# Table rows moved by two entries, rows computed first, three scatters put later, router logits in eight products

## The chip, the cores and the metric

The kernel runs on one core of a Trainium2 chip. The metric is the time of one execution on the device, in microseconds (us); a kernel is timed in several executions and their median counts. The engines of the core are TensorE (PE in the profile, with its weight loads as PEld), VectorE (DVE), ScalarE (ACT), GpSimd (POOL) and SyncE (SP). Each has its own queue of instructions and waits on semaphores for the others.

## The reference

Four residual stages over x of 4 x 512 rows of 512. The third is attention of x over a context of 4 x 1024 rows; the fourth is a mixture of experts, and around these two the change lies:

```python
router_logits = x2d @ gate_kernel                       # 2048 x 32
routing_weights = softmax(router_logits)
routing_weights, selected_experts = top_k(routing_weights, 8)
routing_weights = routing_weights / sum(routing_weights)
# rows sorted by expert, per expert: silu(x @ gate_proj) * (x @ up_proj) @ down_proj  (512 -> 192 -> 512)
# weighted by routing_weights and added over the 8 chosen experts
```

The first two stages (a decayed scan over the context, and a feed-forward with Hadamard transforms) aren't touched.

## The kernel before, in words

All large products are made of float16 halves: a value is split into hi (ScalarE) and lo (VectorE, the difference), and `three` (L1701 to L1704) issues hi x hi, hi x lo and lo x hi into one PSUM bank.

*Attention and router.* A loop written out over 16 query tiles of 128 rows (NT = 16). The router trails the attention by two tiles: `router_tile` (PE transposes), `router_hi` and `router_lo` (the halves rh, rl), `logits` (PE, 4 x `three` = 12 products of 32 columns against gkh and gkl), `logits_scale` (DVE, L1370, scales the logits on the way out of PSUM), `top8`, `top8_replace`, `select`, `selected_sum`, `routing_weights`, then `rank` (PE, three products) and `place`, which leaves in POS for each row of the tile its eight places in the HBM table `rows_by_expert`, in ascending order (L1422).

*Scatter.* GpSimd stores each tile's rows (512 values, 32 weights, the row's number) eight times, once for each column of POS: `scatter_rows` (L571 to L578), eight indirect DMAs a tile. The last three tiles (13, 14, 15) are counted by column: column w raises `s_add[w]`, and a value of LANDED = 64 says that column w of all three has landed. Before, the order of the last 24 is: tile 13 w 0 to 7; tile 14 w 0 to 3; tile 15 w 0 to 3; then w 4 to 7, tiles 14 and 15 in turn. Low columns belong to low experts, whose tiles are computed first.

*Table.* After the last tile, VectorE and three small products make a table TAB of five rows of TABLE = 168 integers in one partition of the scratch EX (L1556 to L1593). Of row tile t of the expert stage, row 0 has the expert, row 1 the number of landed weights it needs (16 for each expert, "due"), row 2 where its weights lie, row 3 its first row in `rows_by_expert`, row 4 a count for the adds. EX is handed out in order by `ex(n)`, n words of 4 bytes: TCMP 84, CE 1, CI 2, CH 1, TWK 4 x 168, TAB. So TAB begins at word 84 + 1 + 2 + 1 + 672 = 760 of EX, and EX at byte 207,232 of the partition, a multiple of 64. s_tab says that the table is ready.

*Padding.* SyncE fills each expert's list up (`pad_expert`, L500 to L505), one DMA at a time.

*Expert stage.* 159 row tiles (NTILE) of 128 rows, in order of the experts: a loop of 19 turns (LOOPS) with eight tiles written out (U = 8), then 7 tiles (REST). Each tile: transposes (PE L1964), `tile_hi` (ACT L834), `tile_lo` (DVE L1598), `tile_up` (12 products of 384 columns), `tile_silu` (ACT L838), `hidden` (DVE L1607, L1608), `hidden_transpose` (PE L1981, L1982), `hidden_hi` (ACT L842), `hidden_lo` (DVE L1603), `tile_down` (5 products, last L1992, L1993), `weigh` (DVE L1615, L1616), and an indirect DMA that adds into the output (POOL L605). PE's order in a turn is: transposes of tile t+2, hidden_transpose(t), tile_up(t+1), tile_down(t); tile_down waits for hidden_lo(t).

Each engine reads the numbers for its eight tiles from TAB into registers as the first thing of a turn, all with one instruction (TENSOR_LOAD in the trace): `load_ints` (L104) or `load_counts` (L112, which also takes a maximum of each). With i the turn's first tile:

| engine | row of TAB, first index | registers | line |
|---|---|---|---|
| PE | 2, i | 12 | L104 |
| VectorE | 0, i | 8 | L104 |
| ScalarE | 3, i + 4 | 12 | L104 |
| ScalarE | 1, i + 2 | 12 | L112 |
| GpSimd | 4, i | 8 | L112 |

ScalarE then goes on with hidden_hi(t), tile_hi(t+2), the load of tile t+6 (`load_tile`, L856: it waits for pads and buffers) and tile_silu(t+1). Ahead of the loop it loads tile 0 (after s_add[0] = 64 and the first pad), waits for s_tab, reads 12 entries with one instruction over two pieces of six (L864), and loads tiles 1 to 5, each after its own column's s_add. The last 7 tiles have loads of their own: 7 registers on PE, VectorE and GpSimd, 1 and 5 on ScalarE.

Of the kernel before, what the change touches and what calls it, by code (L numbers as in the profile page):

```python
# [125 lines left out]
def build(nc, a_x, a_ctxT, a_ctxr, a_kv, a_mask, a_winT, a_woutT, a_cols, a_rows, a_wug, a_wdT,  # L126
          a_gk, a_exp, a_ident, a_had, a_hadf, a_tri, d_exp, d_kv, d_row, d_down, a_out):
    ctx = ExitStack()
    with ctx:
# [233 lines left out]
        def _(sp):  # L363
# [152 lines left out]
            for e in range(2 * WP):  # L516
                pad_expert(e, 16 * e)
            sp.wait_ge(s_tab, 1)

# [18 lines left out]
        def _(pool):  # L538
# [79 lines left out]
        def _(act):  # L618
# [177 lines left out]
            def router_exp(t):  # L796
                act.wait_ge(s_nb, t + 1)
                act.activation(rexp, rlog, ACT.Exp, bias=RS[:, 0:1]).then_inc(s_rex, 1)

            act.wait_ge(s_gk, 16)  # L800
            act.activation(gkh[:, :, :], gk, ACT.Copy, scale=E_S).then_inc(s_gkh, 1)

# [62 lines left out]
            rows = [act.snap(x, donate=True, min_val=0, max_val=NE * CAP + (SPARES - 1) * P) for x in entries[LEAD:]]  # L865
            due = [act.alloc_register(f"first_due{i}") for i in range(LEAD)]
            for to, of in zip(due, entries):
                act.reg_alu(to, of, 16, ALU.max)
                act.free_register(of)
            due = [act.snap(x, donate=True, min_val=16, max_val=16 * NE) for x in due]  # L870
# [36 lines left out]
        def _(dve):  # L907
# [166 lines left out]
            def tile_root_and_choose(m, n, cols, t):  # L1074

                tile_root_start(m, n, cols)
                logits_scale(t)
# [322 lines left out]
            def choose(t):  # L1400

                logits_scale(t)
                top8(t)
# [6 lines left out]
            def place_first(t):  # L1410
                dve.wait_ge(s_rkp, t + 1)
                v.tensor_tensor(RP[:, :], PS[:, 7 - (t == NT - 1), NE:2 * NE], SEL[:, :], ALU.mult).then_inc(s_rk, 1)

# [11 lines left out]
            dve.wait_ge(s_gkh, 1)  # L1425
            v.scalar_tensor_tensor(gkl[:, :, :], gk, E_S, gkh[:, :, :], ALU.mult, ALU.subtract).then_inc(s_gkl, 1)
            dve.wait_ge(s_mask, 16)
# [104 lines left out]
            root_start(1)  # L1532
            logits_scale(a)
            root_square(1, 0)
# [30 lines left out]
            dve.wait_ge(s_tq, 4)  # L1565
            v.tensor_scalar(TCMP[0:NE, :], TROW[0:NE, :], CE[0:NE, 0:1], None, ALU.is_ge).then_inc(s_tq, 1)
            dve.wait_ge(s_tp, 3)
            erow, start = PS[0:1, 2, 0:TABLE], PS[0:1, 2, TABLE:2 * TABLE]
            trow = TROW[0:1, :]
            v.tensor_scalar(TAB[:, 0, :], erow, NE - 1.0, None, ALU.min).then_inc(s_tq, 1)  # L1570
            v.tensor_scalar(TAB[:, 1, :], erow, NE - 1.0, 1.0, ALU.min, ALU.add).then_inc(s_tq, 1)
            v.scalar_tensor_tensor(TWK[:, 0, :], erow, float(LIST), trow, ALU.mult, ALU.add).then_inc(s_tq, 1)
            v.scalar_tensor_tensor(TWK[:, 2, :], trow, 1.0 - SPARES, start, ALU.add, ALU.subtract).then_inc(s_tq, 1)
            v.tensor_scalar(TCUM[:, :], PS[0:1, 2, 2 * TABLE:2 * TABLE + NE], 1.0, None, ALU.add).then_inc(s_tq, 1)
            dve.wait_ge(s_tq, 10)
            v.tensor_scalar(TAB[:, 2, :], TAB[:, 0, :], WP - 1, None, ALU.bitwise_and).then_inc(s_tq, 1)
# [9 lines left out]
            dve.wait_ge(s_tq, 19)
            v.tensor_scalar(TODD[:, :], TODD[:, :], SPARES - 1, None, ALU.bitwise_and).then_inc(s_tq, 1)
            dve.wait_ge(s_tq, 20)
            v.tensor_tensor(TAB[:, 3, :], TAB[:, 3, :], TODD[:, :], ALU.add).then_inc(s_tq, 1)
# [53 lines left out]
        def _(pe):  # L1643
# [214 lines left out]
            def logits(t):  # L1858
                last = t == NT - 1
                pe.wait_ge(s_rlo, t + 1)  # L1860
                for k in range(KC):
                    done = three(PS[:, 7 - last, 0:NE], rh[last][:, k, :], rl[last][:, k, :], gkh[:, k, :], gkl[:, k, :], k == 0, k == KC - 1)
                done.then_inc(s_lg, 1)

            def rank(t):

                pe.wait_ge(s_sel, t + 1)
                pe.wait_ge(s_ss, t + 1)
                out = PS[:, 7 - (t == NT - 1), NE:2 * NE]
                mm(out, tri[:, 0, :], SEL[:, :], start=True, stop=False)  # L1870
# [219 lines left out]
```

## Time and profile before

| | |
|---|---|
| median of 3 runs | 1503.49 us (1494.99 to 1507.39) |
| the profiled execution, its own time | 1494.65 us |
| span in the profile | 1492.9 us (1.75 us lie around it) |
| TensorE busy | 1384.7 us, 93% |
| VectorE busy | 1021.5 us, 68% |
| ScalarE busy | 505.9 us, 34% |
| GpSimd busy | 383.3 us, 26% |
| granted TensorE clock, mean | 0.978 |

Durations come from the one profiled execution. A share of busy time leaves register loads, waits and the issue of DMAs out, so ScalarE's 34% says nothing of the time its queue spends on them.

### The profile page before, as it was taken

How to read it: one execution, taken by the hardware profiler on the slowest of the kernel's cores; microseconds unless marked ns; L12 is line 12 of the kernel's file. 1: busy time of each engine (PE TensorE's matmuls, PEld its weight loads, DVE VectorE, ACT ScalarE, POOL GpSimd, SP SyncE). 2: the span in 40 equal slices, each digit the busy share in tenths (PEclk: the TensorE clock that was granted, in tenths of full speed). 3: DMA queues.
4: the chain of work that ended last, by engine and by line, in shares of the span. 5: the costliest groups of instructions: out<-in, count | busy, mean ns of one | idle time of the engine just before them, and what ended most of it. 6: DMA issues, size and time to landing. Idle time of an engine off the chain costs nothing.

```text
span 1492.9 us, 27045 instructions
## 1 busy us (share of the span) xinstructions
PE 1384.7 (93%) x7525; PEld 756.2 (51%) x7526; DVE 1021.5 (68%) x2467; ACT 505.9 (34%) x916; POOL 383.3 (26%) x313
## 2 busy tenths in 40 slices
PE   4899999999999999999998499999999998998997
PEld 2344444444444444455554265555665655565554
DVE  7879857976985656788877366666665655565664
ACT  0445543434444434422222123223332322232222
POOL 1000000000000000036667433433433444333343
PEclk9899999999999999999999699999999999999998
DMA  9976776766667787648769888888988888888785
GB/s 370 379 267 211 254 250 219 248 196 211 232 221 222 236 280 261 232 167 303 284 235 353 270 218 222 199 225 228 243 223 217 217 207 211 175 194 204 130 146 84
DMA packets 132696, 345.04 MB, mean 231 GB/s; under 512 B 15008, under 2 KB 19616, under 8 KB 125728
## 3 DMA queue, kind: packets, MB, share of 16 engines
q1 hardware_dynamic: 73488, 206.72, 41.1%
q0 software_dynamic: 34640, 85.74, 26.0%
q10 hardware_dynamic: 24512, 51.89, 11.0%
q8 instruction: 27, 0.44, 0.1%
q14 instruction: 29, 0.24, 0.1%
HBM read 192.68 MB, written 151.62 MB: 231 GB/s over the span
## 4 chain that ended last, share of the span: by engine, by line
PE 66%; DVE 13%; DMA 6%; ACTq 5%; issue 4%; ACT 3%; SPq 1%; DVEq 0%; POOLq 0%
PE PS L1702 17%; PE PS L1704 17%; PE PS L1703 17%; PE PS L1964 4%; ACTq L112 4%; DMA CST<-in_kv 2%; PE PS L1993 2%; PE PS L1992 2%; DMA split_experts<-HT 2%; DMA rows_by_expert<-X 1%; ACTq L104 1%; PE PS L1981 1%; PE PS L1982 1%; DVE HT L1148 1%; DMA X<-in_x 1%
## 5 line engine op out<-in xcount | busy, mean ns | idle before, releaser
L605 POOL DMA_INDIRECT out<-BIG,EX x159 | 247.1, 1554 | 396.6 <-issue 208.6
L1702 PE MATMUL PS<-BIG 128*128 (+1 forms) x795 | 269.5, 339 | 43.9 <-DVE BIG L1603 42.3
L1704 PE MATMUL PS<-BIG 128*128 (+1 forms) x795 | 269.5, 339 | 0.0
L1703 PE MATMUL PS<-BIG 128*128 (+1 forms) x795 | 269.4, 339 | 0.0
L1702 PE MATMUL PS<-HT,BIG 128*128 128x512 f16 (+1 forms) x512 | 194.1, 379 | 3.2 <-DVE HT L1132 1.4
L1703 PE MATMUL PS<-HT,BIG 128*128 128x512 f16 (+1 forms) x512 | 194.1, 379 | 0.0
L1704 PE MATMUL PS<-HT,BIG 128*128 128x512 f16 (+1 forms) x512 | 194.0, 379 | 0.0
L842 ACT ACTIVATE BIG<-PS 128x256 f16<-128x256 f32 x159 | 60.9, 383 | 298.4 <-PE PS L1982 209.1
L577 POOL DMA_INDIRECT rows_by_expert<-HT,POS x128 | 124.8, 975 | 99.5 <-DVE POS L1422 64.4
L1703 PE MATMUL PS<-BIG,EX 128*128 128x512 f16 (+1 forms) x376 | 143.2, 381 | 0.0
L1704 PE MATMUL PS<-BIG,EX 128*128 128x512 f16 (+1 forms) x376 | 143.2, 381 | 0.0
L1702 PE MATMUL PS<-BIG,EX 128*128 128x512 f16 (+1 forms) x376 | 143.0, 380 | 0.0
L1603 DVE TENSOR_TENSOR BIG<-PS,BIG 128x256 f16<-128x256 f32 x159 | 67.4, 424 | 94.8 <-ACT BIG L842 93.7
L1607 DVE SCALAR_TENSOR_TENSOR BIG<-PS,BIG 128x192 f32<-128x192 f32 x159 | 56.6, 356 | 100.3 <-ACT BIG L838 100.3
L1702 PEld LDWEIGHTS PS<-BIG 128*128 128x128 f16 x795 | 78.1, 98 | 92.4 <-issue 52.9
L1598 DVE SCALAR_TENSOR_TENSOR BIG<-PS,BIG 128x512 f16<-128x512 f32 x159 | 109.9, 691 | 15.8 <-ACT BIG L834 5.7
L1616 DVE TENSOR_SCALAR BIG<-PS,BIG 128x512 f32<-128x512 f32 x159 | 119.3, 751 | 0.0
L668 ACT ACTIVATE HT<-HT 128x1280 f16<-128x1280 f32 x64 | 81.2, 1268 | 95.2 <-DMA split_experts<-HT 93.9
L1964 PE MATMUL PS<-ident,BIG 128*128 128x128 f32 x636 | 98.7, 279 | 11.8 <-DMA BIG<-rows_by_expert 10.1
L569 POOL MEMSET HT<- 128x105 f32 x1 | 0.2, 185 | 422.6 <-DMA split_experts<-HT 422.6
L1704 PEld LDWEIGHTS PS<-BIG 128*128 128x128 f16 x795 | 78.3, 98 | 58.7 <-issue 1.4
L838 ACT ACTIVATE BIG<-PS 128x192 f32<-128x192 f32 x159 | 52.5, 330 | 153.4 <-PE PS L1704 153.4
(264 smaller groups left out, 2254.5 us busy)
## 6 DMA issues: line engine op xcount, KB each, us to landing
BIG<-rows_by_expert ACTq DMA_DIRECT2D x159, 280.0 KB, 4.8
HT<-in_experts SPq DMA_DIRECT2D x64, 640.0 KB, 4.7
BIG<-split_experts SPq DMA_DIRECT2D x32, 1152.0 KB, 8.4
split_experts<-HT SPq DMA_DIRECT2D x96, 320.0 KB, 2.4
CST<-in_kv SPq DMA_DIRECT2D x64, 256.0 KB, 4.8
split_context<-RT SPq DMA_DIRECT2D x64, 256.0 KB, 4.5
BIG<-split_context SPq DMA_DIRECT2D x7, 2048.0 KB, 11.4
rows_by_expert<-X SPq DMA_DIRECT2D x32, 280.0 KB, 7.8
```

What stands on the lines that cost most here:

```text
L112: eng.reg_load(loaded, table)
L577: pool.indirect_dma_start(d_row, bass.IndirectOffsetOnAxis(ap=POS[:, t % ZN, c:c + 1], axis=0), ZR[:, t % ZN, :], None).then_inc(s_ids[t % ...
L605: pool.indirect_dma_start(a_out, bass.IndirectOffsetOnAxis(ap=IDY[:, u % V:u % V + 1], axis=0), yt[u % V], None, compute_op=ALU.add).then_ ...
L668: act.activation(eoh, est[h], ACT.Copy, scale=E_S).then_inc(s_eh, 1)
L842: act.activation(eah[p], PS[:, 4, 0:2 * P], ACT.Copy).then_inc(s_ah2, 1)
L1598: v.scalar_tensor_tensor(xl[p], PS[:, p, :].rearrange("p (k n) -> p k n", n=P), H_S, xh[p], ALU.mult, ALU.subtract).then_inc(s_xl, 1)
L1603: v.tensor_tensor(eal[p], PS[:, 4, 0:2 * P], eah[p], ALU.subtract).then_inc(s_al2, 1)
L1616: v.tensor_scalar(yt[u % V], PS[:, 5 + u % 2, :], xg[u][:, bass.ds(e + D, 1)], None, ALU.mult).then_inc(s_y, 1)
L1702: mm(out, lh, rh, start=first, stop=False)
L1703: mm(out, lh, rl, start=False, stop=False)
L1704: return mm(out, ll, rh, start=False, stop=last_group)
L1964: last = nc.tensor.transpose(PS[:, u % 2, k * P:(k + 1) * P], xg[u][:, k * P:(k + 1) * P], ident[:, :])
```

## The change

- TAB's row 1 (due) is written two entries further on (DUE = 2), and read two entries further on: ScalarE's load of it begins at index i + 4 in place of i + 2. The 12 entries ahead of the loop become two loads of 8 registers, one of row 1 and one of row 3.
- Rows 1 and 3 are computed first, in 7 VectorE instructions, from one more product (`place`, bank 6) and one more column of CH, and s_tab rises to 1; the rest follows and raises it to 2. Only ScalarE's first loads go by 1; PE, SyncE and GpSimd wait for 2.
- CH is `ex(2, F16)` in place of `ex(1, F16)`, so all that comes behind it in EX, TAB too, lies one word further on.
- Of tile 13 only w 0 to 4 are scattered at first; w 5, 6 and 7 come with those of tiles 14 and 15. The number of scatters (24) stays.
- Router logits: gkh and gkl lie side by side, and for each of the four chunks one product of 64 columns (rh with both) and one of 32 (rl with gkh) are issued: 8 in place of 12. VectorE adds the two halves of 32 with one reduction in place of the scaling; the scale goes into the exponential and the negated maximum.

```diff
-        gkh = sb("gkh", [P, KC, NE], F16)
-        gkl = sb("gkl", [P, KC, NE], F16)
+        gks = sb("gks", [P, KC, 2 * NE], F16)
+        gkh, gkl = gks[:, :, 0:NE], gks[:, :, NE:2 * NE]
...
-        CH = ex(1, F16)
+        CH = ex(2, F16)
...
-            scatter_rows(NT - 3)
+            scatter_rows(NT - 3, range(5))
             for t in range(NT - 2, NT):
                 scatter_rows(t, range(4))
             for w in range(4, TOPK):
-                for t in range(NT - 2, NT):
+                for t in range(NT - 3 + (w == 4), NT):
                     scatter_rows(t, (w,))
-            pool.wait_ge(s_tab, 1)
+            pool.wait_ge(s_tab, 2)
...
             def experts_due(name, t, count):
-                return load_counts(act, name, TAB[0:1, 1, bass.ds(t, count)], 16, 16 * NE)
+                return load_counts(act, name, TAB[0:1, 1, bass.ds(t + DUE, count)], 16, 16 * NE)
...
             act.wait_ge(s_tab, 1)
-            entries = [act.alloc_register(f"first{i}") for i in range(2 * LEAD)]
-            act.reg_load(entries, TAB[0:1, 1:4:2, 0:LEAD])
+            entries = [act.alloc_register(f"first{i}") for i in range(2 * U)]
+            act.reg_load(entries[0:U], TAB[0:1, 1, 0:U])
+            act.reg_load(entries[U:], TAB[0:1, 3, 0:U])
...
-            def logits_scale(t):
+            def logits_sum(t):
                 dve.wait_ge(s_lg, t + 1)
-                v.tensor_scalar(rlog, PS[:, 7 - (t == NT - 1), 0:NE], 1.0 / (H_S * E_S), None, ALU.mult).then_inc(s_L, 1)
+                halves = PS[:, 7 - (t == NT - 1), 0:2 * NE].rearrange("p (h e) -> p e h", h=2)
+                v.reduce_sum(rlog, halves, AXX).then_inc(s_L, 1)
...
             v.tensor_copy(CH[0:NE, 0:1], CI[0:NE, 1:2]).then_inc(s_tq, 1)
+            v.tensor_scalar(CH[0:NE, 2:3], CI[0:NE, 1:2], -1.0, float(LIST), ALU.mult, ALU.add).then_inc(s_tq, 1)
...
+            v.tensor_tensor(TWK[:, 1, :], place, trow, ALU.add).then_inc(s_tq, 1)
+            v.tensor_scalar(TAB[:, 1, DUE:TABLE], erow[:, 0:TABLE - DUE], NE - 1.0, 1.0, ALU.min, ALU.add).then_inc(s_tq, 1)
+            dve.wait_ge(s_tq, 8)
+            v.tensor_scalar(TODD[:, :], TWK[:, 1, :], -float(NE * LIST), 0.0, ALU.add, ALU.max).then_inc(s_tq, 1)
+            v.tensor_scalar(TAB[:, 3, :], TWK[:, 1, :], float(NE * LIST), float(P), ALU.min, ALU.mult).then_inc(s_tq, 1)
+            dve.wait_ge(s_tq, 10)
+            v.tensor_scalar(TODD[:, :], TODD[:, :], SPARES - 1, None, ALU.bitwise_and).then_inc(s_tq, 1)
+            v.tensor_scalar(TAB[:, 1, DUE:TABLE], TAB[:, 1, DUE:TABLE], 16, None, ALU.mult).then_inc(s_tq, 1)
+            dve.wait_ge(s_tq, 12)
+            v.scalar_tensor_tensor(TAB[:, 3, :], TODD[:, :], float(P), TAB[:, 3, :], ALU.mult, ALU.add).then_inc(s_tq, 1)
+            dve.wait_ge(s_tq, 14)
+            dve.sem_inc(s_tab, 1)
...
                 for k in range(KC):
-                    done = three(PS[:, 7 - last, 0:NE], rh[last][:, k, :], rl[last][:, k, :], gkh[:, k, :], gkl[:, k, :], k == 0, k == KC - 1)
+                    mm(bank[:, 0:2 * NE], rh[last][:, k, :], gks[:, k, :], start=(k == 0), stop=False)
+                    done = mm(bank[:, 0:NE], rl[last][:, k, :], gkh[:, k, :], start=False, stop=(k == KC - 1))
...
-            pe.wait_ge(s_tq, 6)
+            pe.wait_ge(s_tq, 7)
+            mm(PS[0:1, 6, 0:TABLE], CH[0:NE, 2:3], TCMP[0:NE, :], start=True, stop=True)
```

## Rows read from the trace of the kernel before

**Rows 1.** The chain that ended last, its first line (shares of the span by line)
```profile
by line: PE PS L1702 17.0%; PE PS L1704 16.7%; PE PS L1703 16.7%; issue 4.3%; PE PS L1964 4.1%; ACTq L112 3.9%; DMA CST<-in_kv 2.3%; PE PS L1993 2.1%; PE PS L1992 2.1%; DMA split_experts<-HT 1.7%; DMA rows_by_expert<-X 1.3%; ACTq L104 1.1%;
```
**Rows 2.** Waits of PE, 845 to 1455: total us, times, longest
```profile
PE PS L1702 <- DVE BIG L1603: 41.2, 19, 3.7
```
**Rows 3.** PE's load at one turn's start, then the timeline there: start, us
```profile
L104 PEldq TENSOR_LOAD <-EX x1: 870/870/870, 877.3 to 877.3; - x1
...
878.32 0.42 PEld L1964 LDWEIGHTS PS<-ident,BIG 128*128 128x128 f32 x4 [0.34 <-issue]
...
881.67 0.38 ACT L842 ACTIVATE BIG<-PS 128x256 f16<-128x256 f32 x1 [3.91 <-issue]
...
882.66 0.39 PE L1702 MATMUL PS<-BIG 128*128 x1 [1.51 <-DVE BIG L1603]
```
**Rows 4.** An attention turn's window: length; PE, PEld, DVE, ACT, POOL busy; PEclk; DMA
```profile
692.72:705.20 12.48, 12.48 (x81) 6.90 (x80) 10.62 (x42) 3.67 (x6) 7.80 (x8) 1.00 0.77 263
```
**Rows 5.** Register loads by line, whole span: ns min/median/max
```profile
L104 PEldq TENSOR_LOAD <-EX x20: 847/956/2377, 839.8 to 1457.0; - x20
L104 DVEq TENSOR_LOAD <-EX x20: 601/631/1707, 843.5 to 1458.8; - x20
L104 ACTq TENSOR_LOAD <-EX x20: 296/800/1555, 844.0 to 1457.6; - x20
...
L112 POOLq TENSOR_LOAD <-EX x20: 572/582/2302, 829.3 to 1460.1; - x20
L112 ACTq TENSOR_LOAD <-EX x20: 1876/2807/4792, 845.7 to 1457.9; - x20
...
L864 ACTq TENSOR_LOAD <-EX x1: 3490/3490/3490, 831.5 to 831.5; - x1
```
**Rows 6.** Register loads of the last seven tiles, 1455 to 1462
```profile
L112 ACTq TENSOR_LOAD <-EX x1: 1876/1876/1876, 1457.9 to 1457.9; - x1
...
L104 PEldq TENSOR_LOAD <-EX x1: 1072/1072/1072, 1457.0 to 1457.0; - x1
```
**Rows 7.** The chain in order of time, at three turns' starts: start us, us
```profile
878.75 2.60 ACTq L112
...
909.98 2.80 ACTq L112
...
1130.75 3.97 ACTq L112
...
1165.08 2.77 ACTq L112
```
**Rows 8.** Windows around the turn at 1130, columns as in rows 4
```profile
1133.00:1136.00 3.00, 0.00 (x0) 0.00 (x0) 0.47 (x2) 0.95 (x3) 0.00 (x0) 1.00 0.87 151
1136.00:1139.00 3.00, 2.97 (x10) 1.90 (x11) 1.71 (x5) 0.22 (x1) 0.99 (x1) 0.54 0.34 99
```
**Rows 9.** Timeline of the entry (the row of 824.28 is the chain's)
```profile
818.27 0.20 DVE L1422 TENSOR_SCALAR POS<-M 128x8 int32<-128x8 f32 x1
...
823.02 0.17 DVE L1422 TENSOR_SCALAR POS<-M 128x8 int32<-128x8 f32 x1
...
824.28 2.15 DMA rows_by_expert<-X
...
827.72 0.96 POOL L577 DMA_INDIRECT rows_by_expert<-HT,POS  x1 [0.30 <-issue]
...
831.09 6.21 ACTq L856 DMA_DIRECT2D BIG<-rows_by_expert  x4
...
849.06 0.38 ACT L842 ACTIVATE BIG<-PS 128x256 f16<-128x256 f32 x1 [5.77 <-DMA rows_by_expert<-X]
```
**Rows 10.** Timeline: table and logits of the last tile
```profile
820.25 0.21 PE L1702 MATMUL PS<-gkh,HT 128*128 128x32 f16 x1 [1.41 <-DVE HT L1365]
...
820.79 0.19 DVE L1370 TENSOR_SCALAR RT<-PS 128x32 f32<-128x32 f32 x1 [0.60 <-PE PS L1704]
...
825.00 0.32 DVE L1570 TENSOR_SCALAR EX<-PS 1x168 int32<-1x168 f32 x1 [0.55 <-PE PS L1957]
```

More of the change, by code:

```diff
@@ L47 @@
 LEAD = 6
+DUE = 2
 V = U
@@ L350, in build @@
         s_pd, s_spare, s_pad, s_res = (sem(n) for n in ("pads_step", "spare_rows_stored", "expert_padded", "residual_stored"))
-        s_tp, s_tq, s_tab = sem("table_product"), sem("table_step"), sem("tables_ready")
+        s_tp, s_tq, s_tab = sem("table_product"), sem("table_step"), sem("rows_then_all_tables_ready")
         s_wl = sem("expert_landed")
@@ L517, in _ @@
                 pad_expert(e, 16 * e)
-            sp.wait_ge(s_tab, 1)
+            sp.wait_ge(s_tab, 2)
             def replace_expert(e, h):
@@ L797, in router_exp @@
                 act.wait_ge(s_nb, t + 1)
-                act.activation(rexp, rlog, ACT.Exp, bias=RS[:, 0:1]).then_inc(s_rex, 1)
+                act.activation(rexp, rlog, ACT.Exp, scale=1.0 / (H_S * E_S), bias=RS[:, 0:1]).then_inc(s_rex, 1)
             act.wait_ge(s_gk, 16)
-            act.activation(gkh[:, :, :], gk, ACT.Copy, scale=E_S).then_inc(s_gkh, 1)
+            act.activation(gkh, gk, ACT.Copy, scale=E_S).then_inc(s_gkh, 1)
             def count_keys(b):
@@ L862, in _ @@
             act.wait_ge(s_tab, 1)
-            entries = [act.alloc_register(f"first{i}") for i in range(2 * LEAD)]
-            act.reg_load(entries, TAB[0:1, 1:4:2, 0:LEAD])
-            rows = [act.snap(x, donate=True, min_val=0, max_val=NE * CAP + (SPARES - 1) * P) for x in entries[LEAD:]]
-            due = [act.alloc_register(f"first_due{i}") for i in range(LEAD)]
-            for to, of in zip(due, entries):
+            entries = [act.alloc_register(f"first{i}") for i in range(2 * U)]
+            act.reg_load(entries[0:U], TAB[0:1, 1, 0:U])
+            act.reg_load(entries[U:], TAB[0:1, 3, 0:U])
+            rows = [act.snap(x, donate=True, min_val=0, max_val=NE * CAP + (SPARES - 1) * P) for x in entries[U:]]
+            due = [act.alloc_register(f"first_due{i}") for i in range(U - DUE)]
+            for to, of in zip(due, entries[DUE:U]):
                 act.reg_alu(to, of, 16, ALU.max)
+            for of in entries[0:U]:
                 act.free_register(of)
@@ L1076, in tile_root_and_choose @@
                 tile_root_start(m, n, cols)
-                logits_scale(t)
+                logits_sum(t)
                 tile_root_half(m, cols, 0)
@@ L1400, in choose @@
             def choose(t):
-                logits_scale(t)
+                logits_sum(t)
                 top8(t)
@@ L1411, in place_first @@
                 dve.wait_ge(s_rkp, t + 1)
[L1412 removed]
+                v.tensor_tensor(RP[:, :], PS[:, 7 - (t == NT - 1), 2 * NE:3 * NE], SEL[:, :], ALU.mult).then_inc(s_rk, 1)
             def place(t):
@@ L1425, in _ @@
             dve.wait_ge(s_gkh, 1)
-            v.scalar_tensor_tensor(gkl[:, :, :], gk, E_S, gkh[:, :, :], ALU.mult, ALU.subtract).then_inc(s_gkl, 1)
+            v.scalar_tensor_tensor(gkl, gk, E_S, gkh, ALU.mult, ALU.subtract).then_inc(s_gkl, 1)
             dve.wait_ge(s_mask, 16)
@@ L1532, in _ @@
             root_start(1)
-            logits_scale(a)
+            logits_sum(a)
             root_square(1, 0)
@@ L1564, in _ @@
             v.tensor_copy(CH[0:NE, 1:2], PS[0:NE, 1, 0:1]).then_inc(s_tq, 1)
-            dve.wait_ge(s_tq, 4)
+            dve.wait_ge(s_tq, 5)
             v.tensor_scalar(TCMP[0:NE, :], TROW[0:NE, :], CE[0:NE, 0:1], None, ALU.is_ge).then_inc(s_tq, 1)
             dve.wait_ge(s_tp, 3)
-            erow, start = PS[0:1, 2, 0:TABLE], PS[0:1, 2, TABLE:2 * TABLE]
+            place, erow, start = PS[0:1, 6, 0:TABLE], PS[0:1, 2, 0:TABLE], PS[0:1, 2, TABLE:2 * TABLE]
             trow = TROW[0:1, :]
+            v.tensor_tensor(TWK[:, 1, :], place, trow, ALU.add).then_inc(s_tq, 1)
@@ L1570, in _ @@
+            v.tensor_scalar(TAB[:, 1, DUE:TABLE], TAB[:, 1, DUE:TABLE], 16, None, ALU.mult).then_inc(s_tq, 1)
[3 more added lines that the diff above has]
+            dve.sem_inc(s_tab, 1)
             v.tensor_scalar(TAB[:, 0, :], erow, NE - 1.0, None, ALU.min).then_inc(s_tq, 1)
-            v.tensor_scalar(TAB[:, 1, :], erow, NE - 1.0, 1.0, ALU.min, ALU.add).then_inc(s_tq, 1)
@@ L1572, in _ @@
-            v.scalar_tensor_tensor(TWK[:, 0, :], erow, float(LIST), trow, ALU.mult, ALU.add).then_inc(s_tq, 1)
             v.scalar_tensor_tensor(TWK[:, 2, :], trow, 1.0 - SPARES, start, ALU.add, ALU.subtract).then_inc(s_tq, 1)
             v.tensor_scalar(TCUM[:, :], PS[0:1, 2, 2 * TABLE:2 * TABLE + NE], 1.0, None, ALU.add).then_inc(s_tq, 1)
-            dve.wait_ge(s_tq, 10)
+            dve.wait_ge(s_tq, 15)
             v.tensor_scalar(TAB[:, 2, :], TAB[:, 0, :], WP - 1, None, ALU.bitwise_and).then_inc(s_tq, 1)
-            v.tensor_scalar(TAB[:, 1, :], TAB[:, 1, :], 16, None, ALU.mult).then_inc(s_tq, 1)
@@ L1578, in _ @@
-            v.tensor_tensor(TWK[:, 1, :], TWK[:, 0, :], start, ALU.subtract).then_inc(s_tq, 1)
+            dve.wait_ge(s_tq, 16)
             v.scalar_tensor_tensor(TWK[:, 3, :], erow, float(NE), TWK[:, 2, :], ALU.is_ge, ALU.mult).then_inc(s_tq, 1)
-            dve.wait_ge(s_tq, 15)
+            dve.wait_ge(s_tq, 18)
             v.tensor_scalar(TAB[:, 2, :], TAB[:, 2, :], E16, None, ALU.mult).then_inc(s_tq, 1)
-            v.tensor_scalar(TAB[:, 3, :], TWK[:, 1, :], float(NE * LIST), None, ALU.min).then_inc(s_tq, 1)
@@ L1584, in _ @@
-            v.tensor_scalar(TODD[:, :], TWK[:, 1, :], -float(NE * LIST), 0.0, ALU.add, ALU.max).then_inc(s_tq, 1)
+            dve.wait_ge(s_tq, 19)
             v.tensor_tensor(TAB[:, 4, :], TWK[:, 3, :], start, ALU.add).then_inc(s_tq, 1)
[L1586 to L1589, printed above, removed]
@@ L1590, in _ @@
             dve.wait_ge(s_tq, 21)
-            v.tensor_scalar(TAB[:, 3, :], TAB[:, 3, :], P, None, ALU.mult).then_inc(s_tq, 1)
-            dve.wait_ge(s_tq, 22)
             dve.sem_inc(s_tab, 1)
@@ L1860, in logits @@
                 pe.wait_ge(s_rlo, t + 1)
+                bank = PS[:, 7 - last, :]
                 for k in range(KC):
-                    done = three(PS[:, 7 - last, 0:NE], rh[last][:, k, :], rl[last][:, k, :], gkh[:, k, :], gkl[:, k, :], k == 0, k == KC - 1)
+                    mm(bank[:, 0:2 * NE], rh[last][:, k, :], gks[:, k, :], start=(k == 0), stop=False)
+                    done = mm(bank[:, 0:NE], rl[last][:, k, :], gkh[:, k, :], start=False, stop=(k == KC - 1))
                 done.then_inc(s_lg, 1)
@@ L1868, in rank @@
                 pe.wait_ge(s_ss, t + 1)
-                out = PS[:, 7 - (t == NT - 1), NE:2 * NE]
+                out = PS[:, 7 - (t == NT - 1), 2 * NE:3 * NE]
                 mm(out, tri[:, 0, :], SEL[:, :], start=True, stop=False)
@@ L1999, in _ @@
             tile_transpose(1, 1, 0)
-            pe.wait_ge(s_tab, 1)
+            pe.wait_ge(s_tab, 2)
             with pe.Fori(0, LOOPS) as it:
```

2 lines of the change are left out of this document (1 added, 1 removed).

## The prediction

> **What bounds the kernel now.** I read the page's busy table first: TensorE is busy for 93% of the span, so little is to be won outside it. Second the chain that ended last, by line [rows 1]: behind the products stand two lines that do no arithmetic, ScalarE's register loads at L112 (3.9%, 58 us) and L104 (1.1%, 16 us). Third the waits of PE in the expert stage [rows 2]: one wait carries all of them, tile_down for VectorE's hidden_lo (L1603), 19 times, 41.2 us together, 3.7 at most. Nineteen is the number of turns of the loop. The timeline at a turn's start says why [rows 3]: hidden_hi (L842) sat idle for 3.91 us on "issue", because ScalarE's two loads stand ahead of it in its queue; it starts at 881.67, hidden_lo follows, and PE, which ran out of work 1.51 us earlier, goes on at 882.66. So at each turn's start the sum of ScalarE's two loads decides. The rest of the stage, and the attention loop with PE at 12.48 of 12.48 us [rows 4], is bound by PE.
>
> **How long a load takes.** The rows sort the loads in two kinds [rows 5]. Fast ones: 12 registers in 0.80 us (ScalarE, row 3 of TAB) and 0.96 (PE), 8 in 0.63 and 0.58. Slow one: 12 in 2.81 (ScalarE, row 1). One register takes 0.30. The last tiles add [rows 6]: 7 registers on PE in 1.07, 5 of row 1 in 1.88. These fit one reading: about 0.23 us an access, four registers an access where the piece begins at a word divisible by four, one at a time for what is left over, and one at a time throughout where it doesn't begin so. Then 12 is 3 accesses, 8 is 2, 7 is 4 (one of four, three single), and slow 12 is 12 times 0.23, which is 2.8. Now the words: TAB begins at word 760 of EX, its rows are 168 long, both divisible by four. PE, VectorE and GpSimd begin at multiples of eight, row 3 at i + 4, all fast; row 1 begins at i + 2, slow. No reading by row or helper does as well: L112 is fast on GpSimd.
>
> **The change at the loads.** Moving row 1 by two gives it index i + 4. But CH takes one word more, so TAB begins at word 761. No row begins at a word divisible by four any longer: row 1 stays slow, and row 3, PE's, VectorE's and GpSimd's turn slow. I work out what this costs a turn:
> - Mean of the slow load: 58.2 us of the chain less 1.9 for the last one, over 19, 2.96 us; of the fast one, 16.4 less 0.3 over 19, 0.85. ScalarE's load of row 3 grows by 2.1 us. It stands whole in the chain [rows 1], so hidden_hi, hidden_lo and tile_down come 2.1 us later.
> - PE's own load grows by the same 2 us. Before, it ran from 877.3 to 878.2, and PE's next weight load was at 878.32 [rows 3], all but hidden; it will end near 880.1, and transposes and tile_up come 1.8 us later. They took until about 881.2 and will take until about 883.0, while ScalarE is through at 883.8 and tile_down can start at 884.8. So PE's delay lies under ScalarE's and adds nothing; it cuts the idle time in two, 1.8 and 1.8.
> - VectorE's load (0.6 to 1.9, begun after PE's last product) ends near 881, ahead of hidden_hi. GpSimd's grows by 1.3 in a turn of 31.2 [rows 7], and it is busy for 26% of the span; covered.
> - 19 x 2.1 = +40. Bounds: the fastest loads give 1.8 a turn, +34; if 44 single accesses of three engines in the same few us hinder each other as the slowest loads show (4.79 against 2.81), 3.3 a turn, +63. I take 40, the mean of what ran.
> - The clock. At 1130.75 the slow load took 3.97 us, PE did nothing over 1133 to 1136, and the granted clock was then 0.54, near the lower level of 1.2 GHz [rows 8]. That turn lasted 34.33 us against 31.23 [rows 7]; 1.37 is the longer load, so some 1.8 is the clock. Three turns of the 19 show such a fall, all with PE idle for over 3 us. Two shorter idles with work between should seldom do it; I add two more falls, +4, and bound it by none and by all 16 others, 16 x 1.8 = 29.
>
> **Entry of the expert stage.** Tile 15's first column was scattered at 827.72, with a pitch of 1.27, and ScalarE loaded tile 0 at 831.09 [rows 9]. With three scatters of tile 13 behind it, the column goes out 3.8 us sooner, at 823.91; its places are ready at 823.19 [rows 9], tile 14's first turn (818.8) finds its places at 818.47. The first pad landed at 826.4 [rows 9], so tile 0 is loaded at 827.3 and all to tile_up(0) comes 3.8 sooner. Late next is ScalarE: the table. It needs 7 instructions from 825.0 at 0.32 or less [rows 10] and three waits, so s_tab 1 rises near 827.5, in time. The two loads of 8 are single accesses by my reading: 16 x 0.29 (L864's rate [rows 5]) = 4.6 us in place of 3.49; it ends near 832.3, while tile_silu(0) isn't due before 838, so it is covered. s_tab 2 rises some 0.7 us later than the table did; PE and SyncE come to it much later. The first hidden_hi (849.06 [rows 9]) follows at 849.06 - 3.8 plus the longer load counted above. Bounds: 0, since around 840 the DMA engines are full, and -5. I take -3.8.
>
> **Router.** Per tile PE saves four products at the pitch of small ones (12 within 0.54 us to VectorE's start [rows 10]), 26 ns each, 0.1 us, less what 64 columns need over 32: between 0.05 and 0.1, over the 14 tiles whose logits stand in PE's full queue -1 us, bounds 0 and -2. The reduction of 64 elements stands for a scaling of 0.19; the row of 168 from PSUM takes 0.32, so 0 to +0.1, on the path only for tiles 14 and 15. Nothing.
>
> **Sum.** +40 + 4 - 3.8 - 1 = +39.2 us. On the profiled execution's 1494.65 (span 1492.9 and 1.75 around it) that is 1533.9; it lies 8.8 under the median of the runs, 1503.49, on which it is 1542.7. The runs differ by 12 us and I can't say which kind comes more often; I forecast 1542, on the median.
>
> **Rivals.**
> 1. *The width of a load doesn't hang on the word it begins at.* The slow load's registers or its place behind another load could make it slow; then the loop stays, and -3.8 - 1 remain: 1498.7. Against it: 12 registers of row 3 in 0.80 beside 12 of row 1 in 2.81 on the same engine, and five of row 1 alone that are slow too. The Trainium skill (Runtime: NRT & Kernel Launch, section Instruction fetch mechanics) states of register loads from HBM about 200 ns a register, in bulk too; by that rule no alignment would matter and this rival would be right. The trace doesn't agree for SBUF: 0.80 us for 12. Chance 0.10.
> 2. *The loads do turn fast*, because what counts is the index within a row or I have counted EX wrongly. This is the other side: at 19 turns' starts ScalarE's row 1 load falls from 2.96 to 0.85, the 41.2 us of waits [rows 2] shrink by up to 38, as PE idles 2.2 a turn. 1503.49 - 38 - 4.8 = 1461. It decides from the first turn: L112 on ScalarE near 0.8. Chance 0.07.
> 3. *The clock falls at most turns*, because two idles of 1.8 us in 6.5 act as one long one. For it: PE is idle for over half of that stretch. Against it: single idles of 1.5 left the clock at 1.00. 1542 - 4 + 16 x 1.8 = 1567. Chance 0.08.
>
> **How the numbers follow.** Forecast 0.75, rivals 0.10, 0.07 and 0.08. 1% (15 us) is about what a measurement of this kernel can tell from no change. The forecast's low end: +34, no falls, -5, -2 on 1494.65 gives 1522; +63 in place of +40 gives 1565, rival 3 gives 1567, and I go a little beyond both. So 1520 to 1573; rivals 1 and 2, 0.17 together, lie outside. Slower by over 1%: 0.75 + 0.08 and nothing of the others, 0.83; within 1%: rival 1, 0.10; faster: rival 2, 0.07.
>
> **What would show it.** TENSOR_LOAD at L104: ScalarE's median near 2.8 in place of 0.80, PE's near 2.8, VectorE's near 1.9, all of them; L112 on ScalarE unchanged, on GpSimd near 1.9. PE's wait for L1603 about 1.8 to 2 a turn, and beside it 1.8 for its own load, 19 times each. The distance of two turns near 33.3 us. Tile 0's load near 827.3. L112 on ScalarE near 0.8 would make the whole forecast wrong; loads as said with a turn of 31.2 would mean that they are hidden.

## The result, and the profile after

The changed kernel took 1536.66 us (median of 4 runs, 1531.39 to 1538.39), the kernel before, run beside it, 1500.33 (4 runs, 1494.99 to 1507.39): a ratio of 1.0233, 95% interval 1.018 to 1.0287: slower, though the interval leaves open whether by a full 2%. In the two profiled executions the span grew from 1492.9 to 1535.0 us, by 42.1. Lines of the changed kernel are a little further on: L105 and L113 are the register loads that were L104 and L112, L1610 is hidden_lo, L843 hidden_hi, L1974 the transposes.

The register loads of the changed kernel by line (ns min/median/max, first and last start), against [rows 5]:

```profile
L105 PEldq TENSOR_LOAD <-EX x20: 1780/3152/6162, 840.1 to 1498.7; - x20
L105 DVEq TENSOR_LOAD <-EX x20: 1852/2242/3948, 841.5 to 1500.5; - x20
L105 ACTq TENSOR_LOAD <-EX x20: 292/2926/4997, 842.5 to 1499.2; - x20
...
L113 POOLq TENSOR_LOAD <-EX x20: 1623/2515/4272, 830.4 to 1501.8; - x20
L113 ACTq TENSOR_LOAD <-EX x20: 1861/2610/4636, 847.6 to 1499.6; - x20
```

All that were fast are slow: ScalarE's row 3 went from 0.80 to 2.93 us, PE's from 0.96 to 3.15, VectorE's from 0.63 to 2.24, GpSimd's from 0.58 to 2.5. The one that was slow stayed so, 2.81 and 2.61. Nothing came out faster in exchange for the move of row 1.

PE's waits in the changed kernel over the turns of the loop, 870 to 1497 (total us, times, longest), and in the kernel before over 870 to 1455:

```profile
PE PS L1974 <- issue: 44.3, 18, 3.9
PE PS L1709 <- DVE BIG L1610: 25.1, 16, 3.4
```

```profile
PE PS L1702 <- DVE BIG L1603: 38.0, 18, 3.7
PE PS L1964 <- issue: 1.7, 4, 0.6
```

The wait for hidden_lo shrank, and a new one of 44.3 us stands in front of the transposes, with "issue" as its releaser: no semaphore, but PE's own queue, busy with its load. 39.7 us of waits became 69.4. One turn's start in the changed kernel's timeline, against [rows 3]:

```profile
948.93 0.65 PE L1974 MATMUL PS<-ident,BIG 128*128 128x128 f32 x4 [1.89 <-issue]
...
951.43 0.33 PE L1711 MATMUL PS<-BIG 128*128 x1
952.77 0.38 ACT L843 ACTIVATE BIG<-PS 128x256 f16<-128x256 f32 x1 [6.43 <-issue]
...
953.75 0.39 PE L1709 MATMUL PS<-BIG 128*128 x1 [1.99 <-DVE BIG L1610]
```

Where PE stood still once for 1.51 us, it stands still twice, 1.89 and 1.99; hidden_hi sat idle for 6.43 us in place of 3.91. The windows of the loop up to PE's last load (length; PE, PEld, DVE, ACT, POOL; clock; DMA), of the kernel before and then of the changed one:

```profile
870.00:1455.00 585.00, 545.27 (x3345) 342.79 (x3343) 358.48 (x874) 174.14 (x436) 225.96 (x146) 0.99 0.85 204
```

```profile
870.00:1497.00 627.00, 557.59 (x3348) 346.81 (x3347) 359.05 (x874) 174.19 (x436) 226.07 (x146) 0.97 0.81 190
```

All 42 us of the span are here. 29.7 are waits. The other 12.3 are PE's own busy time for the same products: the mean granted clock is 0.97 in place of 0.99. Two stretches, in the turns that begin at 878.0 and 1217.0:

```profile
881.50:884.70 3.20, 3.20 (x13) 1.63 (x12) 0.00 (x0) 0.00 (x0) 1.55 (x1) 0.50 1.05 131
1226.20:1229.40 3.20, 2.62 (x8) 1.41 (x9) 1.68 (x6) 0.77 (x2) 0.00 (x0) 0.50 0.36 92
```

Nine turns of this loop have such a fall of the clock to 1.2 GHz, three had one before.

This split into waits and busy time isn't yet a list of prices, since a slower PE fills a wait that would otherwise stand there. ScalarE's two loads in two turns on end, and the start of the third, show what sets the length of a turn:

```profile
L105 ACTq TENSOR_LOAD <-EX x1: 3437/3437/3437, 878.0 to 878.0; - x1
L113 ACTq TENSOR_LOAD <-EX x1: 4037/4037/4037, 881.5 to 881.5; - x1
...
L105 ACTq TENSOR_LOAD <-EX x1: 2709/2709/2709, 913.3 to 913.3; - x1
L113 ACTq TENSOR_LOAD <-EX x1: 2617/2617/2617, 916.1 to 916.1; - x1
...
L105 ACTq TENSOR_LOAD <-EX x1: 2711/2711/2711, 946.4 to 946.4; - x1
```

The first turn lasts 35.3 us and its loads 7.5, the second 33.1 and 5.3: both turns are their two loads and 27.8 us more, though the clock was at half for 3.4 us of the first. It fell between PE's two idles, and PE's slower work lay under ScalarE's loads. In both kernels it is the same 27.8 in every turn without a fall (27.6 in the last), and in the kernel before 29.4 to 29.5 in the three with one. Over the 18 turns (from one start of ScalarE's first load to the next) that begin at 877.8 (before) and 878.0 (changed), the turns grew by 41.5 us and their loads by 40.4 (74.5 to 114.8, 4.1 to 6.4 a turn). So nine falls cost only 1.1 us more than three did; four of the nine cost nothing.

At the entry, ScalarE's first two register loads in the changed kernel, and then its timeline (the loads of tiles 0 to 3, and the first hidden_hi):

```profile
L865 ACTq TENSOR_LOAD <-EX x1: 3697/3697/3697, 827.2 to 827.2; - x1
L866 ACTq TENSOR_LOAD <-EX x1: 4167/4167/4167, 830.9 to 830.9; - x1
```

```profile
826.78 10.17 ACTq L857 DMA_DIRECT2D BIG<-rows_by_expert  x4
...
850.58 0.38 ACT L843 ACTIVATE BIG<-PS 128x256 f16<-128x256 f32 x1 [9.35 <-issue]
```

Tile 0 is loaded at 826.78, 4.3 us sooner than in [rows 9], but the first hidden_hi starts at 850.58, 1.5 later than its 849.06. The chain that ended last runs through both loads, and through tile 1's load behind them in ScalarE's queue:

```profile
830.90 4.17 ACTq L866
...
835.42 4.41 DMA BIG<-rows_by_expert
```

ScalarE comes to the loop's first register loads at 842.5 in place of 844.0, and these two take 7.6 us in place of 4.6.

The router did as its step said: one turn of the attention loop of the changed kernel lasts 12.40 us, in [rows 4] it lasted 12.48, PE without a gap in both; its window in the changed kernel:

```profile
692.54:704.94 12.40, 12.40 (x77) 6.82 (x76) 10.55 (x42) 3.67 (x6) 7.81 (x8) 1.00 0.76 264
```

At the router's end little of it is to be seen: the last tile's places are computed at 822.34 in place of 823.02, and the two kernels of runs 2 and 3, which have the old router, have them at 823.29 and 824.71.

### The profile page after: what moved, and what is told of

It reads as the page before. It is cut to its first block, busy times and chain, and to the rows that moved or that the text cites. A ratio compares the mean times of both kernels' runs of the same rounds, so it can differ in the third digit from the quotient of the medians.

```text
span 1535.0 us, 26920 instructions
## 1 busy us (share of the span) xinstructions
PE 1394.8 (91%) x7462; PEld 757.6 (49%) x7463; DVE 1021.3 (67%) x2466; ACT 505.4 (33%) x916; POOL 383.3 (25%) x313
## 4 chain that ended last, share of the span: by engine, by line
PE 65%; DVE 13%; ACTq 8%; DMA 5%; issue 5%; ACT 3%; SPq 1%; DVEq 0%; POOLq 0%
PE PS L1709 17%; PE PS L1711 16%; PE PS L1710 16%; PE PS L1974 4%; ACTq L113 4%; ACTq L105 4%; DMA CST<-in_kv 2%; PE PS L2003 2%; PE PS L2002 2%; DMA split_experts<-HT 2%; PE PS L1991 1%; PE PS L1992 1%; DVE HT L1151 1%; DMA X<-in_x 1%; PE PS L1888 1%
## 5 line engine op out<-in xcount | busy, mean ns | idle before, releaser
L1709 PE MATMUL PS<-BIG 128*128 (+1 forms) x795 | 274.0, 345 | 28.1 <-DVE BIG L1610 26.4
L1710 PE MATMUL PS<-BIG 128*128 (+1 forms) x795 | 273.5, 344 | 0.0
L1711 PE MATMUL PS<-BIG 128*128 (+1 forms) x795 | 273.4, 344 | 0.0
L843 ACT ACTIVATE BIG<-PS 128x256 f16<-128x256 f32 x159 | 60.9, 383 | 340.4 <-PE PS L1992 207.2
L1610 DVE TENSOR_TENSOR BIG<-PS,BIG 128x256 f16<-128x256 f32 x159 | 67.4, 424 | 138.0 <-ACT BIG L843 136.9
L1974 PE MATMUL PS<-ident,BIG 128*128 128x128 f32 x636 | 99.5, 280 | 59.3 <-issue 50.6
L1974 PEld LDWEIGHTS PS<-ident,BIG 128*128 128x128 f32 x636 | 80.1, 144 | 97.0 <-issue 61.5
```

What stands on the lines that cost most here:

```text
L1610: v.tensor_tensor(eal[p], PS[:, 4, 0:2 * P], eah[p], ALU.subtract).then_inc(s_al2, 1)
L1709: mm(out, lh, rh, start=first, stop=False)
L1710: mm(out, lh, rl, start=False, stop=False)
L1711: return mm(out, ll, rh, start=False, stop=last_group)
L1974: last = nc.tensor.transpose(PS[:, u % 2, k * P:(k + 1) * P], xg[u][:, k * P:(k + 1) * P], ident[:, :])
```

## The experiments

**1. The table back at a word divisible by four.** The theory: the one word by which CH grew is the loss, and without it the change would gain.

```diff
-        CH = ex(2, F16)
+        CH = ex(5, F16)
```

> The changed kernel with CH three words longer, so that the table begins at word 764 of EX, divisible by four; nothing else differs. Theory (four registers an access where the piece begins at a word divisible by four): all loads of 12 turn fast, ScalarE's two near 0.8 us each, PE's near 0.9, PE waits at a turn's start for less than 0.3 us, and the time falls by some 75 us against the changed kernel, to about 1460, 40 below the kernel before. Rival 1 (the word doesn't matter): as the changed kernel, 1537.

Measured: 1447.61 us (1444.42 to 1451.95), a ratio of 0.9643 to the kernel before (0.9616 to 0.9669). It beats both kernels. Its loads, and PE's waits over 870 to 1414:

```profile
L105 PEldq TENSOR_LOAD <-EX x20: 846/870/1990, 835.6 to 1414.5; - x20
L105 ACTq TENSOR_LOAD <-EX x20: 293/811/2387, 840.8 to 1415.1; - x20
...
L113 ACTq TENSOR_LOAD <-EX x20: 567/798/2696, 843.3 to 1415.4; - x20
```

```profile
PE PS L1709 <- DVE BIG L1610: 4.2, 5, 2.1
PE PS L1974 <- issue: 1.2, 3, 0.4
```

Two fast loads of ScalarE in a row fit under PE's work; of 39.7 us of waits before, 5.4 are left. The gain is 53.7 us in the medians (the kernel before at 1501.29 beside it) where I had put 40, and 42.8 in the profiled spans. Part of the difference is which executions were profiled: the kernel before's is among its fastest (1494.65), the aligned kernel's is its slowest (1451.95). Of the loop's three falls of the clock one is left.

**2. The one word alone.** The kernel before, with CH two words long and nothing else.

```diff
-        CH = ex(1, F16)
+        CH = ex(2, F16)
```

> The kernel before with CH two words long in place of one, so that its table begins at word 761; nothing else differs. Theory: the whole loss of the change and a little more, as the gains of the entry are missing: ScalarE's load at L104 near 2.8 us, +40 us, 1540. Rival 1: no change, 1500.

Measured: 1535.22 us (1534.61 to 1537.29), ratio 1.0237 (1.021 to 1.0263). The changed kernel's ratio is 1.0233. One word of scratch in front of the table makes all of the loss, to within what these runs can tell.

**3. The two entries alone.** The kernel before, table at word 760, only row 1 written and read two entries on, and the first entries in two loads of 8.

```diff
-                return load_counts(act, name, TAB[0:1, 1, bass.ds(t, count)], 16, 16 * NE)
+                return load_counts(act, name, TAB[0:1, 1, bass.ds(t + DUE, count)], 16, 16 * NE)
```

> The kernel before with row 1 written and read two entries further on and the first 12 entries read by two loads of 8; the table stays at word 760. Theory: ScalarE's load at L112 falls from 2.8 to 0.8 us, the 41 us of PE's waits shrink to a few, about 1463. Rival (PE is then held by its own load, or by something else that comes as late): half of it, 1480. Rival 1: no change, 1500.

Measured: 1448.20 us (1447.19 to 1452.75), ratio 0.9662 (0.9633 to 0.9692), the same as the aligned kernel, and 15 us under my forecast. Of the whole change, the two entries carry the gain, once the table lies right. The rows computed first, the scatters and the router are what the aligned kernel has beyond this one; together they bring nothing that can be told (1447.61 against 1448.20).

**4 and 5. The loads one by one.** The aligned kernel with register loads of other lengths and entries added at the end of ScalarE's queue.

> The aligned kernel with 19 more register loads at the end of ScalarE's queue, each on a line of its own, whose values nothing uses. Theory: 12 registers from entries 0, 4 and 8 take 0.8 us each, from 1, 2 and 3 take 2.7; 1 to 8 registers from entry 0 take 0.3, 0.5, 0.8, 0.3, 0.5, 0.8, 1.0, 0.6; 4 from entry 2 take 1.0; a gap in the list of registers, or the list reversed, changes nothing (0.8). Rival (the list of registers decides): with a gap 2.7, without one 0.8 at any entry. For two pieces of 4 or of 6 I have no forecast beyond 0.6 to 3.0: either each piece has its own accesses of four, or none has.

The first attempt told nothing: the program keeps no load whose registers nothing uses, and the trace had none of them (it ran as the aligned kernel, 1446.33 us). In the second each loaded register goes into a maximum that a last small DMA uses; that work lengthens its time to 1466.12 us and is no part of the reading.

```diff
+            act.reg_load(T[0:12], TAB[0:1, 0, 1:13])
+            use(T[0:12])
...
+            act.reg_load(T[0:2] + T[4:14], TAB[0:1, 0, 0:12])
```

> As the run of the loads alone, but each loaded register goes into a maximum that a last small DMA uses, so that the loads stay in the program. Theory: 12 registers from entries 0, 4 and 8 take 0.8 us each, from 1, 2 and 3 take 2.7; 1 to 8 registers from entry 0 take 0.3, 0.5, 0.8, 0.3, 0.5, 0.8, 1.0, 0.6; 4 from entry 2 take 1.0; a gap in the list of registers, or the list reversed, changes nothing (0.8). Rival (the list of registers decides): with a gap 2.7, without one 0.8 at any entry. For two pieces of 4 or of 6 I have no forecast beyond 0.6 to 3.0.

Measured, in the order of entries 0, 1, 2, 3, 4 with 12 registers; 1, 2, 3, 4, 5, 7 and 8 registers from entry 0; 4 registers from entry 2; 12 from entry 0 into a list with a gap, and reversed; two pieces of 6, two of 4:

```profile
L917 ACTq TENSOR_LOAD <-EX x1: 1292/1292/1292, 1436.7 to 1436.7; - x1
L919 ACTq TENSOR_LOAD <-EX x1: 3276/3276/3276, 1438.3 to 1438.3; - x1
L921 ACTq TENSOR_LOAD <-EX x1: 3277/3277/3277, 1441.8 to 1441.8; - x1
L923 ACTq TENSOR_LOAD <-EX x1: 2616/2616/2616, 1445.4 to 1445.4; - x1
L925 ACTq TENSOR_LOAD <-EX x1: 788/788/788, 1448.3 to 1448.3; - x1
...
L929 ACTq TENSOR_LOAD <-EX x1: 281/281/281, 1450.5 to 1450.5; - x1
L931 ACTq TENSOR_LOAD <-EX x1: 500/500/500, 1450.9 to 1450.9; - x1
L933 ACTq TENSOR_LOAD <-EX x1: 704/704/704, 1451.5 to 1451.5; - x1
L935 ACTq TENSOR_LOAD <-EX x1: 315/315/315, 1452.3 to 1452.3; - x1
L937 ACTq TENSOR_LOAD <-EX x1: 554/554/554, 1452.8 to 1452.8; - x1
...
L941 ACTq TENSOR_LOAD <-EX x1: 966/966/966, 1454.5 to 1454.5; - x1
L943 ACTq TENSOR_LOAD <-EX x1: 553/553/553, 1455.6 to 1455.6; - x1
L945 ACTq TENSOR_LOAD <-EX x1: 921/921/921, 1456.4 to 1456.4; - x1
L947 ACTq TENSOR_LOAD <-EX x1: 791/791/791, 1457.5 to 1457.5; - x1
L949 ACTq TENSOR_LOAD <-EX x1: 782/782/782, 1458.6 to 1458.6; - x1
L951 ACTq TENSOR_LOAD <-EX x1: 1473/1473/1473, 1459.7 to 1459.7; - x1
L953 ACTq TENSOR_LOAD <-EX x1: 576/576/576, 1461.7 to 1461.7; - x1
```

Four registers cost 0.32 us (entry 0), less than two (0.50), and eight (0.55) less than three (0.70). Count accesses, four registers each from a word divisible by four and one each otherwise: 1 access 0.28 to 0.32, 2 accesses 0.50 to 0.58, 3 accesses 0.70 to 0.79, 4 accesses 0.92 to 0.97, 6 accesses 1.47, 12 accesses 2.62. (The two rows that aren't shown fit: 12 registers from entry 8 in 0.79, 6 from entry 0 in 0.77.) The first three rows are longer than that, 1.29 for 3 accesses and 3.28 for 12; while they ran, the DMA engines were busy for 0.86, 0.54 and 0.50 of the time, and for none of it from the fourth row on. Neither a gap nor a reversed list of registers matters, so rival 1's reason (the registers) is out. Of two pieces, each has its accesses of four for itself. ScalarE's 0.80 and 2.81 and GpSimd's 0.58, medians of the kernel before, agree with this table; PE's 0.96 for 3 accesses and VectorE's 0.63 for 2 lie a little above it, which was made on ScalarE alone. Single ones are longer by far: the kernel before's two pieces of 6 took 3.49 us, six accesses that took 1.47 here.

**6 and 7. One engine's rows fast, the others' slow.** The changed kernel with the five rows laid out one by one, so that each can begin at a word divisible by four or one behind it.

```diff
-        TAB = ex(5 * TABLE, I32, p=1).rearrange("p (a t) -> p a t", a=5)
+        TAB = Table([1, 1, 0, 1, 1])    # word of each row, modulo 4; the other run: [1, 0, 1, 0, 1]
```

> The changed kernel with the rows of the table laid apart, so that only PE's (row 2) begins at a word divisible by four of EX; ScalarE's two, VectorE's and GpSimd's stay one word off. Theory: ScalarE's two slow loads decide and PE's lay under them, so nothing is won: 1535, with all of PE's waits at tile_down (some 80 us) and none for its own load. Rival (the two add up): the 50 us of PE's waits for its own load go, 1487.

Measured: 1565.33 us (1561.81 to 1567.02), ratio 1.0435 (1.0384 to 1.0485). A fast load made the kernel 29 us slower, and it lies 30 above my forecast. PE's waits over its loop, and the loop's window (its lines are ten further on: L1620 is hidden_lo, L1984 the transposes):

```profile
PE PS L1719 <- DVE BIG L1620: 73.4, 18, 5.9
PE PS L1984 <- issue: 1.1, 3, 0.6
```

```profile
870.00:1527.00 657.00, 582.45 (x3371) 361.05 (x3370) 361.60 (x879) 175.88 (x440) 226.81 (x146) 0.93 0.77 183
```

The waits are what the theory had said: all at tile_down, 74.5 us in place of 69.4, so PE's own load did lie under ScalarE's two. But PE is busy for 582 us in place of 558 with the same products, at a mean clock of 0.93: the one long idle of each turn, 3.3 to 5.9 us, is followed by a stretch at half clock in 18 turns of 18. That was rival 3, at another place than I had put it. ScalarE's loads aren't the reason: over the 18 turns they take 108.9 us, less than the changed kernel's 114.8, and what the turns last beyond them is 538.9 us against 506.4. The idle now ends with tile_down, and PE's slow work behind it lies under nothing.

> The changed kernel with only ScalarE's rows (1 and 3) at words divisible by four; PE's, VectorE's and GpSimd's are one word off. Theory: PE's own load is now the bound, 2 us a turn: 1448 + 40 to 50 = 1490 to 1498, with PE's waits at its first transpose and hardly any at tile_down. If the two added up instead of overlapping, this run's gain on 1536 and that of the run with only PE's row fast would sum to the 89 us that the fully aligned table gave.

Measured: 1505.04 us (10 runs, 1498.31 to 1511.26), ratio 1.0033 (1.0002 to 1.0064), the same as the kernel before. PE's waits over 870 to 1467:

```profile
PE PS L1984 <- issue: 42.1, 18, 4.2
```

They are as forecast, and all for PE's own load; the time is 7 us above the forecast range. PE is busy for 554.9 us of this window, for 538.5 of the aligned kernel's, and 9 of the 18 turns have a fall of the clock. In medians, loads off their word on PE (with VectorE's and GpSimd's) cost 57 us over the aligned kernel, such loads on ScalarE (with the same two) 118, and all together 89: they overlap, as said, and the falls of the clock after the long idles come on top where they don't.

**8. The order of the scatters.** The aligned kernel with the old order.

```diff
-            scatter_rows(NT - 3, range(5))
+            scatter_rows(NT - 3)
...
-                for t in range(NT - 3 + (w == 4), NT):
+                for t in range(NT - 2, NT):
```

> The aligned kernel with the order of the last 24 scatters as before the change. Theory: tile 0 is loaded 3.8 us later (near 831) and the time rises by 3 to 4 us on the aligned kernel's 1447.6, to 1451. Rival (the entry is held by something else, as the DMAs of weights and pads, since the kernel before with the two entries moved was as fast at 1448.2): within 1 us of it.

Measured: 1447.49 us (1445.46 to 1449.05), ratio 0.9657 (0.9612 to 0.9702): no difference from the aligned kernel's 1447.61. The rival held. In the aligned kernel tile 0 is loaded 3.8 us sooner (827.66 against 831.45), its first hidden_hi starts 2.2 us sooner, but by the third the lead is gone:

```profile
845.40 0.38 ACT L843 ACTIVATE BIG<-PS 128x256 f16<-128x256 f32 x1 [6.22 <-issue]
...
854.67 0.38 ACT L843 ACTIVATE BIG<-PS 128x256 f16<-128x256 f32 x1 [1.40 <-PE PS L1992]
```

```profile
847.56 0.38 ACT L843 ACTIVATE BIG<-PS 128x256 f16<-128x256 f32 x1 [3.92 <-DMA rows_by_expert<-X]
...
854.17 0.38 ACT L843 ACTIVATE BIG<-PS 128x256 f16<-128x256 f32 x1 [1.40 <-PE PS L1992]
```

In these two executions it went to the clock: PE runs the aligned kernel's first products of the loop, 846.38 to 851.89, at a granted clock of 0.50, and those of this run, 848.54 to 854.13, at 1.00. Whether that is so in every execution wasn't tried. The last of the 24 scatters is issued within 0.3 us of the same moment in either order.

**9 and 10. PE kept busy through the wait.** To see whether the 29 us between run 6 and the changed kernel are the clock, run 6 with products on constants into an unused bank, in the wait of each turn's first tile.

```diff
                     tile_up(t + 1, (u + 1) % 2, at[u + 1])
+                    if u == 0:
+                        for _ in range(12):
+                            mm(PS[:, 7, :], tri[:, 0, :], tri[:, 0:4, :].rearrange("p a n -> p (a n)"), start=True, stop=True)
                     tile_down(t, u % 2, at[u])
```

> The kernel with only PE's row fast (1565, clock 0.949, half clock for 95 us of the expert stage) with twelve products of 512 columns on constants into an unused bank between tile_up and tile_down of each turn's first tile, 2.6 us of PE's 4 us of waiting there. Theory (what the run was slower than the changed kernel by is the clock, which falls after one long idle and not after two short ones): the falls of the clock go, from 18 turns to less than 5, and the time falls by 30 to 40 us, to 1525 to 1535, though PE does more. Rival (ScalarE's and the other engines' loads make it slow, not the clock): 1565 or a little more.

Measured: 1533.62 us (1532.17 to 1534.62), ratio 1.0237 (1.0186 to 1.0288), 32 us less than run 6 by adding work. Its loop's window:

```profile
870.00:1496.00 626.00, 597.95 (x3592) 367.79 (x3591) 362.40 (x882) 175.63 (x440) 228.37 (x147) 0.99 0.80 192
```

The mean clock is 0.99 again, falls are left in 4 turns. ScalarE's two loads take the same as in run 6 (108.6 us over the 18 turns), and what the turns last beyond them is 507.0 us in place of 538.9, next to the changed kernel's 506.4. So the 29 us were the clock, and the added products lie wholly under ScalarE's loads.

> The changed kernel itself with seven such products (1.5 us) in the second of PE's two idles of a turn. Theory: the clock's 9 falls (34 us at 1.2 GHz, worth half of that) become 5 or fewer, the time falls by 8 to 17 us, to 1520 to 1529; the slow loads' own price stays. Rival: the first idle, for PE's own load, is what lets the clock fall, and the time stays at 1537.

Here seven such products stand in the changed kernel itself. Measured: 1538.37 us (1533.48 to 1540.18), ratio 1.0256 (1.0202 to 1.0309): nothing won. Its mean clock is 0.97 as without them, with 8 falls, and PE waits 40.2 us for its own load, up to 3.6 in one turn. My theory of 8 to 17 us was wrong and the rival held: filling the second idle doesn't help, as falls come behind the first. Run 7 shows the first idle alone: PE waits for nothing but its own load there, and 9 turns have a fall, behind idles of 2.1 to 4.2 us. They aren't only the turns whose loads ran longest: three of run 10's eight falls stand behind idles of 1.9 and 2.0.

## Why the prediction was right

- *How a load takes its time*: right, and confirmed to single accesses by run 5. The reading from a handful of rows (8 quicker per register than 7, 12 quicker than 7) was enough. It was then not kept to at the entry, see below.
- *The table's word*: right. It was a step of arithmetic on the scratch's layout, not a row of the profile, and it decided the sign: runs 1 and 2 turn the kernel by one to three words of padding.
- *ScalarE's loads bound, PE's own lies under them*: right (1.89 and 1.99 us of idle in the turn shown against 1.8 and 1.8 forecast, and run 6's waits), but for two turns of 18 in which PE's own load ran long (4.5 and 4.9 us), the clock fell and no second wait was left. The term of +40 was right in size: 18 turns' loads grew by 40.4 us, 2.2 a turn against 2.1. PE's waits rose by only 29.7 because the falls of the clock turned waiting into slower work.
- *The bounds of that term*: the upper one, 3.3 a turn, doesn't follow from the two numbers beside it (the slowest load of 4.79 less the fast one's mean of 0.85 is 3.9). Nothing hung on it.
- *The clock*: the number of falls was too small, six more in place of two, and the price of one too high for the place where they came. Behind the last wait of a turn a fall cost 1.6 to 1.7 us in the kernel before, near my 1.8; of the nine here four lay under ScalarE's loads, and the term came to 1.1 us in place of 4. That more falls came and each cost less is luck, as far as the sum goes: I had not seen that a fall can lie under ScalarE's loads.
- *Rival 3* (the clock falls at most turns) was priced for two short idles, where falls came in 9 turns of 18 and cost 1.1 us more than before. It came in full in run 6, for one long one: 15 falls more than in the kernel before, and 33.6 us more in its 18 turns beyond their loads, 2.2 a fall where I had said 1.8. In 10 of its turns the clock stayed down for 6.8 us and not for 3.4.
- *The entry*: -3.8 was wrong. The scatters did go out sooner, but ScalarE's two first loads took 7.9 us, not 4.6, and tile 1's load, which I hadn't looked at, stands behind them; the loop's first loads began 1.5 us sooner and took 3.0 longer. The 4.6 broke my own reading: I took L864's 3.49 us as 12 accesses of 0.29, but its two pieces of 6 begin at words divisible by four and are 6 accesses of 0.58. Run 8 shows that the order of the scatters is worth nothing even with fast loads.
- *The router*: 0.08 us in the one turn compared, within the 0.05 to 0.1 of its step. The -1 us in the whole isn't shown: it is smaller than what kernels with the same router differ by at its end.
- Sum: +39.2 forecast, +36.3 between the medians, +42.1 between the profiled spans. The -3.8 and the +4 were both wrong and happened to cancel; the table's word and the 40 us are what carried the forecast.
- The Trainium skill (Runtime: NRT & Kernel Launch, section Instruction fetch mechanics) has about 200 ns a register, in bulk too, for loads from HBM. Of the loads from SBUF here, those that don't begin at a fourth word agree (2.62 us for 12), those that do don't (0.79): the rule holds here only for registers that aren't loaded by fours.

## What to carry to other kernels

Lay a table of which an engine loads several registers at once so that each piece begins at a multiple of 16 bytes, ask for multiples of four, and pin that down in the allocation: a scratch tile that grows by one word in front of it can cost more than the rest of a change brings. Where a loop's start shows "issue" (no wait that the profile shows) as the releaser, look at the queue's register loads by line, and compare time per register between them. To price a stall, add up the queue that bounds the turn rather than TensorE's waits and busy time: in both kernels every turn without a fall of the clock was ScalarE's two loads and 27.8 us (27.6 in the last). And before shortening a wait of TensorE's, ask whether it was splitting a longer one: after run 6's single idles of 3.3 to 5.9 us, TensorE ran at half clock in every turn, with nothing to hide it.

## What the runs showed of the hardware that was not expected

- Loading four registers is quicker than loading two: 0.32 against 0.50 us.
- Removing a stall of PE's (its own load, 0.89 in place of 3.15 us at the median) cost 29 us, since the idle left over stayed whole, and filling that idle with 12 useless products a turn won 32 us back.
- The same fall of the clock, 3.4 us at 1.2 GHz, cost a turn nothing where PE's slower work was still through before hidden_lo (27.8 us beyond the loads in the turn at 878.0), and 1.6 to 1.7 us where it came behind the last wait (29.4 to 29.5 in the kernel before).
- The same load of 12 single accesses took from 2.6 to 5.0 us on ScalarE in different turns of one execution; which traffic hinders it was not tried. In run 5 it took 3.28 us beside DMA engines busy for half of the time, and 2.62 beside idle ones.
